# Maxima of 64-feature self-attentions from the high parts, as two 64-row tiles

## The diff under test

The high parts of a head are stored on rows 0 to 63 and the low parts on rows 64 to 127 of the first key plane (before, the two parts of a feature lay on neighbouring rows). The first pass multiplies high by high alone, over 64 rows: the first half of the keys on rows 0 to 63, the second half on rows 64 to 127, for which a copy of the high keys lies in the third plane. The second pass's extra rows move from row 64 to rows 0 to 63, where they are one row of negated maxima and zeros against ones, and so its second product has 128 rows where it had 65. A head's stack takes 6 DMAs where it took 4, with the same bytes.

```diff
@@ -50,7 +50,7 @@
 SETS = 3
 LEAD = {16: 5, 64: 4}
 FIRST_LEAD = {16: 3, 64: 3}
-STACK_DMAS = {16: 8, 64: 4}
+STACK_DMAS = {16: 8, 64: 6}
 LATE_TURN = 2
 PBUFS = 6
 
@@ -875,9 +875,13 @@
                         else:
                             planes = [STACK[:, plane, at:at + (T if i % 2 == 0 else a.halves * HALF)].bitcast(F32)
                                       for i, (plane, at) in enumerate(planes_64(a, head))]
-                            moves = (((planes[0], k_parts), (planes[2][0:64, :], k_parts[:, 0, :])),
-                                     ((planes[1], q_parts[:, 0:1, :].to_broadcast([64, 2, a.halves * HALF])),
-                                      (planes[3][0:64, :], q_parts[:, 1, :])))
+                            k_high, k_low, q_high, q_low = (part[:, i, :] for part in (k_parts, q_parts)
+                                                            for i in range(2))
+                            upper, lower = slice(0, 64), slice(64, P)
+                            moves = (((planes[0][upper, :], k_high), (planes[0][lower, :], k_low),
+                                      (planes[2][lower, :], k_high)),
+                                     ((planes[1][upper, :], q_high), (planes[1][lower, :], q_high),
+                                      (planes[3][lower, :], q_low)))
                             for to, part in moves[of_q]:
                                 sp.dma_start(to, part).then_inc(stacked[g % SETS], 16)
                 elif s.kind == "m" and s.a.own:
@@ -892,7 +896,7 @@
                                 sp.dma_start(row.bitcast(F32), MT[of_half:of_half + 4, s.m % 2, :].bitcast(F32))\
                                     .then_inc(m_placed, 16)
                             continue
-                        row = STACK[64:65, plane + 3, :]
+                        row = STACK[0:1, plane + 3, :]
                         sp.dma_start(row.bitcast(F32), MT[hl * TILES:(hl + 1) * TILES, s.m % 2, :].bitcast(F32))\
                             .then_inc(m_placed, 16)
                 elif s.kind == "store":
@@ -1006,9 +1010,10 @@
                         pool.wait_ge(padded, 7)
                     elif s.a.number == 3:
                         for slot in range(SETS):
-                            link(nc.gpsimd.memset(STACK[64:65, 4 * slot + 2, :].bitcast(F32), 1.0))
+                            link(nc.gpsimd.memset(STACK[0:64, 4 * slot + 2, :].bitcast(F32), 1.0))
+                            link(nc.gpsimd.memset(STACK[0:64, 4 * slot + 3, :].bitcast(F32), 0.0))
                     elif s.a.number == 4:
-                        link(nc.gpsimd.memset(STACK[64:65, 11, :].bitcast(F32), 1.0))
+                        link(nc.gpsimd.memset(STACK[0:64, 11, :].bitcast(F32), 1.0))
                     elif s.a.number == 5:
                         link(nc.gpsimd.memset(V16[:, 0:1, :, 16:32], 1.0))
                     nc.gpsimd.drain().then_inc(pads_set, 1)
@@ -1150,8 +1155,10 @@
                             qq = STACK[at:at + 48, base + 1, t % 4 * P:(t % 4 + 1) * P]
                         else:
                             head = s.g if s.a.halves == 2 else 2 * s.g + s.tile // 4
-                            (k_plane, _), (q_plane, _) = planes_64(s.a, head)[0:2]
-                            kk, qq = STACK[:, k_plane, :], STACK[:, q_plane, s.tile * P:(s.tile + 1) * P]
+                            planes = [plane for plane, _ in planes_64(s.a, head)]
+                            rows_ = slice(64 * s.half, 64 * s.half + 64)
+                            kk = STACK[rows_, planes[2 * s.half], :]
+                            qq = STACK[rows_, planes[1], s.tile * P:(s.tile + 1) * P]
                         last = nc.tensor.matmul(PS[:, s.bank, :], qq, kk[:, s.half * HALF:(s.half + 1) * HALF],
                                                 start=True, stop=True)
                     else:
@@ -1224,7 +1231,7 @@
                             heads = [s.g, s.g] if s.a.halves == 2 else [2 * s.g, 2 * s.g + 1]
                             planes = [[STACK[:, plane, :] for plane, _ in planes_64(s.a, head)] for head in heads]
                             passes = [[(p4[0][:, s.c * P:(s.c + 1) * P], p4[1]) for p4 in planes],
-                                      [(p4[2][0:65, s.c * P:(s.c + 1) * P], p4[3][0:65, :]) for p4 in planes]]
+                                      [(p4[2][:, s.c * P:(s.c + 1) * P], p4[3]) for p4 in planes]]
                         for i, by_half in enumerate(passes):
                             for half, (kk, qq) in enumerate(by_half):
                                 last = nc.tensor.matmul(PS[:, bank + half, :], kk, qq[:, half * HALF:(half + 1) * HALF],
```

## What the kernel has to compute

```python
Q, K, V = relu(q @ Wq + bq), relu(k @ Wk + bk), relu(v @ Wv + bv)   # 4 heads of 64
scores = where(key_mask == 0, NEG, einsum('hbqd,hbkd->hbqk', Qh, Kh) / sqrt(64))
attn = softmax(scores) * query_mask
out = layer_norm(einsum('hbqk,hbkd->hbqd', attn, Vh) + q)
```

## Baseline

| what | value |
|---|---|
| time, median of 3 (lowest, highest) | 926.43 us (925.4, 928.58) |
| time of the profiled execution | 935.83 us |
| span of its slowest core, which the rows are of | 934.1 us |
| spans of all cores | 914.3 to 934.1 us |
| granted TensorE clock, mean of that core | 0.879 |
| TensorE matmul / VectorE / ScalarE / GpSimd busy | 87% / 54% / 37% / 15% |
| first-pass products of 64 features (L1155, 128 rows) | 96, 39.4 us |
| second-pass products (L1230) | 192, 59.5 us |

### Profiler output for the unedited kernel

The page is one execution under the profiler, slowest core; times in us unless marked ns, Lnnn a source line. Parts: engine busy times, 40 slices in busy tenths (PEclk is TensorE's granted clock), DMA queues, the critical chain, the costliest instruction groups (busy, mean ns, idle before and its releaser), DMA issues.

```text
span 934.1 us, 10360 instructions; the slowest of 8 cores (914.3 to 934.1 us)
## 1 busy us (share of the span) xinstructions
PE 810.2 (87%) x3351; PEld 387.3 (41%) x3351; DVE 501.4 (54%) x1353; ACT 349.4 (37%) x446; POOL 136.4 (15%) x113
## 2 busy tenths in 40 slices
PE   4989999999999978988997977899967789579783
PEld 2532222233332254554584453544425444344441
DVE  7686566667773145113014486877477473641253
ACT  2333544555556522432311333344433225114121
POOL 5210000000000040002000041233424123310300
PEclk9856888899999989989997879899988889759687
DMA  8640303312300020001001006430001900010000
GB/s 273 93 61 1 51 2 52 52 14 38 52 1 2 0 80 34 1 1 67 1 1 68 1 0 166 106 68 1 2 0 68 201 2 1 1 57 0 1 0 23
DMA packets 15213, 38.36 MB, mean 41 GB/s; under 512 B 3099, under 2 KB 6968, under 8 KB 14264
## 3 DMA queue, kind: packets, MB, share of 16 engines
q1 hardware_dynamic: 15160, 37.70, 18.0%
HBM read 16.63 MB, written 0.52 MB: 18 GB/s over the span
## 4 chain that ended last, share of the span: by engine, by line
PE 73%; DVE 13%; issue 5%; ACT 4%; DMA 2%; SPq 2%; POOL 1%; DVEq 0%; ACTq 0%; POOLq 0%
PE PS L1155 8%; PE PS L1219 8%; PE PS L1271 7%; PE PS L1098 7%; PE PS L1230 6%; PE PS L1216 5%; PE PS L1277 5%; PE PS L1119 3%; PE PS L1129 3%; PE PS L1244 2%; PE PS L1328 2%; DVE MC L1602 2%; PE PS L1083 2%; PE PS L1113 2%; PE PS L1245 2%
## 5 line engine op out<-in xcount | busy, mean ns | idle before, releaser
L1412 ACT ACTIVATE VP<-PS 128x1024 f32<-128x1024 f32 (+1 forms) x160 | 163.4, 1024 | 194.7 <-PE PS L1219 128.1
L1593 DVE CUSTOM_DVE_ANT_0 TMP<-PS,MASK_Q 128x512 bf16<-128x512 f32 x256 | 164.0, 688 | 77.9 <-PE PS L1155 76.4
L1155 PE MATMUL PS<-STACK 48*128 48x512 f32 (+1 forms) x352 | 120.6, 539 | 12.6 <-DMA STACK<-QK 8.7
L1155 PEld LDWEIGHTS PS<-STACK 48*128 48x128 f32 (+1 forms) x352 | 52.9, 207 | 87.2 <-DVE M L1593 38.5
L1219 PE MATMUL PS<-MASK_K,ident_bf 128*128 128x512 bf16 x256 | 84.3, 414 | 0.0
L1412 ACT ACTIVATE VP<-PS,kneg 128x1024 f32<-128x1024 f32 x48 | 53.5, 1115 | 71.6 <-PE PS L1230 59.6
L1593 DVE CUSTOM_DVE_ANT_0 TMP<-PS,KEY_ROW 128x512 bf16<-128x512 f32 x96 | 61.8, 688 | 29.5 <-PE PS L1155 29.3
L1271 PE MATMUL PS<-VP 128*32 128x512 f32 x512 | 73.9, 652 | 0.2 <-ACT VP L1412 0.2
L1023 POOL TENSOR_TENSOR STACK<-QK,block 128x616 fp32r<-128x616 f32 (+1 forms) x16 | 16.6, 1038 | 336.5 <-DVE QK L1557 313.9
L1216 PE MATMUL PS<-STACK 49*128 49x512 f32 x256 | 62.6, 485 | 0.6 <-DMA STACK<-MT 0.5
L1661 DVE RECIPROCAL REC<-PS 128x16 f32<-128x16 f32 x24 | 6.2, 258 | 103.2 <-PE PS L1328 103.2
(11 more groups left out here) (162 smaller groups left out, 1120.4 us busy)
## 6 DMA issues: line engine op xcount, KB each, us to landing
STACK<-QK SPq DMA_DIRECT2D x12, 512.0 KB, 6.9
STACK<-QK SPq DMA_DIRECT2D x36, 128.0 KB, 3.9
STACK<-QK SPq DMA_DIRECT2D x64, 64.0 KB, 3.2
STACK<-QK SPq DMA_DIRECT2D x16, 256.0 KB, 6.4
W_even<-weights SPq DMA_DIRECT2D x3, 1024.0 KB, 5.2
W_odd<-weights SPq DMA_DIRECT2D x3, 1024.0 KB, 5.6
R_even<-rows SPq DMA_DIRECT2D x4, 512.0 KB, 7.1
R_odd<-rows SPq DMA_DIRECT2D x4, 512.0 KB, 6.4
```

What stands on the lines that cost most here:

```text
L1155: last = nc.tensor.matmul(PS[:, s.bank, :], qq, kk[:, s.half * HALF:(s.half + 1) * HALF], start=True, stop=True)
L1412: nc.scalar.activation(PR[0:rows_, s.buf, :], PS[0:rows_, bank:bank + 2, :].rearrange("p a n -> p (a n)"), ACT.Exp, bias=bias, scale=s.a.s ...
L1593: nc.vector.tensor_tensor_reduce(DUMP[:, dump], PS[:, s.bank, :], lowered, 1.0, -3e38, ALU.add, ALU.max, to).then_inc(qm_reduced, 1)
```

## A guess before measuring

VectorE was taken to pace the first groups, TensorE the interleaved part. Savings of 2.1 us there and 1.2 us at the lower clock, against 0.8 us for DMAs, gave -2.5 us: 923.9 us, within 918 to 930.

## On the chip

The change made the kernel slower: 937.05 us (median of 13 runs, 928.92 to 962.95) against 928.58 us of the kernel before (13 runs, 925.4 to 936.35). The profiled execution after the change took 936.79 us; its slowest core spans 935.1 us at a mean granted clock of 0.889.

The account below looks back on a forecast made before the run.

Parts of the forecast that it names:

- Pairs of the first groups: First-pass pairs of first groups and lead, attentions 3 and 4: paced by VectorE, some 22 of 48 save nothing.
- The clock: In stretches VectorE paces, TensorE does less, so its granted clock falls earlier or stays low longer: 930 us; slower: 0.18.
- Pairs in the interleaved part: 21 pairs in attention 3, 5 in attention 4, among second-pass and value products: 0.08 us each, 2.1 us saved.
- Pairs at the lower clock: A few first-pass pairs that ran at the lower clock before the change: perhaps 1.2 us more saved.
- The DMAs: First product of two attentions waits for all DMAs of its head; one more issue may cost 0.8 us together.

## Review

### Why the prediction was wrong

It said 923.9 us, 2.5 us faster, and the kernel took 937.05 us, 0.75% slower by the ratio (interval 0.41% to 1.08%). The main cause is the 64-row pairs of the first pass: with 128-row products put back in the same layout, the two attentions, from VectorE's key masks ahead of attention 3 to the last exponential of attention 4, took 230.21 us instead of 235.06 (mean of the eight cores; 231.04 before the change). The second cause is three more fills of GpSimd, 1.7 us of delay ahead of attention 3.

- **Pairs of the first groups: wrong, and the step that failed.** The prediction called the pairs that are made ahead of the exponentials paced by VectorE and took them out of the sum, since "a product that ends earlier only waits". But they stand among projections of V over 128 rows, and there TensorE set the pace already: a tile of queries (one pair and four projection products) took 1.33 us at full clock, and VectorE's two reductions of it, at 0.61 us, 1.22. With 64 rows the step from a projection to the next pair takes 1.06 us instead of 0.68, and from the pair to the next projection 0.43 instead of 0.65, so a tile takes 1.49 us. By estimate eight tiles make 1.3 us, as much as attention 3 lost from its first reduction to its ninth exponential. The Trainium skill, "TensorEngine Tiling (Array Packing)", section "Key Properties", says that a change of tiling mode drains TensorE; the trace agrees in the step into the pair, which is 0.38 us longer.
- **The clock: named as the strongest way to the other side, at 930 us, and taken for too unlikely.** From the first reduction to the ninth exponential TensorE ran at half clock for 18.7 us in attention 4 instead of 9.8 (mean of cores), and that stretch grew by 3.8 us; in attention 3 it was 7.3 us instead of 6.7. The reason given was that TensorE does less there. Its recorded busy time doesn't bear that out: with the two 64-row products of a pair one after the other on the same rows, TensorE was recorded busy 22.67 us of 24 at the start of attention 4 (21.59 with 128-row products), the clock stayed at half, and the stretch took 48.34 us. (At half clock each product is recorded longer, so busy time counts time and not work.) Low products among full-height ones went with the low clock in all three kernels that have them, side by side or not; which property of them the chip answers to, these runs don't show.
- **Pairs in the interleaved part: right for one unit, wrong in the sum.** 26 pairs at 0.08 us were to give 2.1 us. A unit of second-pass products, pair and value products went from 2.62 to 2.56 us at full clock. But the eleven interleaved pairs behind the ninth exponential of attention 3 gave 0.24 us together, since at the turn of the maxima TensorE now waits 0.24 us for VectorE's last reduction and that unit takes 3.06 us instead of 2.75; the other pairs lie in the stretches that grew. With the two products in series a unit takes 2.80 us, so side by side does overlap, by 0.24 us, and the change of height takes 0.18 of it back.
- **Pairs at the lower clock: wrong in sign.** 1.2 us of gain was said, without a row. At half clock the first tile of attention 4 took 2.36 us before and 2.73 after (slowest cores).
- **The fills: missed.** The change adds three GpSimd fills, and the prediction did not price them. They hold VectorE's key masks: 3.54 us for eight instead of 1.66. With the old kernel's three fills simply doubled, first mask to first reduction grew from 17.22 to 19.04 us (18.88 after the change). The Trainium skill, "SBUF — State Buffer", section "Who interferes with whom", says that VectorE operations in a two-port mode and GpSimd exclude each other for a whole instruction; the trace agrees in that VectorE's operations beside a fill end with it; in which mode they ran it doesn't show.
- **The DMAs: wrong in sign.** 0.8 us of loss was said, and no run shows it. In the new layout, with six smaller DMAs a head, the first reduction of attention 4 comes 1.9 us earlier after the row of key masks is written (16.35 us instead of 18.25). In the profiles' slowest cores 1.0 us of it lies between the last write of Q and the first product (6.45 us instead of 7.45): the last DMA landed 2.66 us after its issue, not 5.05, though more issues stood ahead of it. With 128-row pairs and the added fills moved to ScalarE, so that only the layout was left, the two attentions took 229.03 us, 2.0 us under the kernel before.

On the mean of cores: +1.7 (fills), +1.3 and +3.8 (pairs and clock), -1.9 (DMAs), -0.2 (interleaved), -0.5 (unchanged work in between) and no change in the last units of attention 4, together about +4.0 us, 235.06 against 231.04. The rest of the measured 7 us (0.75% of 928.58) is within its interval; that the slowest core counts, and that the cores now differ by 7.4 us in these attentions instead of 2.9, points the same way, but no run separates it. Moving the added fills to ScalarE while the 64-row pairs stayed did not help: first mask to first reduction got 2.0 us shorter, and the stretch from there to the ninth exponential 2.4 us longer at a lower clock.

### What to carry to other kernels

A lone pair of half-height products between full-height ones can cost more than it saves: among projections the change of height cost 0.40 us a tile and the overlap gave 0.24 back, between second-pass and value products it cost 0.18 and gave 0.24. Read the step into the pair, not only the pair. Before counting a product that ends earlier as free, see which engine sets the pace, and by how much (1.33 against 1.22 us here). Price what low products do to the granted clock as well, and compare it on all cores, since the slowest one sets the time. Count every added fill on GpSimd as a delay of the small VectorE operations that run beside it.

### What the runs showed of the hardware

- Two stretches in which TensorE was recorded busy for nearly all of the time had different granted clocks: 22.67 us of 24 busy at a clock of 0.50 with 64-row products in series, 21.59 us of 24 at 0.80, 1.00, 0.72 and 1.00 with 128-row ones. (Busy time of matmuls is modelled, and at half clock each product is recorded longer.) The Trainium skill, "TensorE: Matmul & The Clock Gate", Part 1, ties the clock to how busy TensorE has been; by the recorded busy time these two runs differ from that.
- A GpSimd fill of 1024 columns takes about as long over one row as over 64: 945 ns for three fills of one row, 956 for six, 956 for six of 64 rows. A key mask of VectorE takes 0.27 to 0.29 us alone and 0.88 to 1.05 us beside a fill, and ends within 0.15 us of it.
- The same bytes in six DMAs onto 64 rows each instead of four, two of them onto 128, landed sooner behind the last issue, 2.66 against 5.05 us. Whether the number or the rows did it, no run separates.
